# Pairing tiles 2 and 3 into block products, block sums of W on GpSimd, row sums of W by transpose and transfers

### What is the reference?

```python
h = gelu(cond_128 @ W0 + b0); h = gelu(h @ W1 + b1)
att = softmax(h @ W2 + b2)                              # 32 x 8
agg_w = einsum('bk,koi->boi', att, weight)              # a 64 x 64 matrix for each batch
agg_b = att @ bias_k
c = einsum('boi,bih->boh', agg_w, x) + agg_b[:, :, None]
xf = c.reshape(-1, 1024)
probs = softmax(xf @ gate_W.T); top 2 of 8, normalised, scattered to w_dense
lora = einsum('ter,eor->to', einsum('td,erd->ter', xf, A) * (w_dense * 2.0)[:, :, None], B)
out = x + xf @ W_base.T + lora
```

### What does the change do?

J0 falls from 2 to 1, so that tiles 2 and 3 no longer take `step` on each engine but `pair` with its block products, as the first pair. All T sums are now made by GpSimd, as soon as W has been split. They are split into halves just before the first pair (T1) and within it (T2, T3, T4). S1 to S3 get memory of their own. The row sums of W are no longer put on diagonals: ACT adds them to columns 16 to 23 of the tile `bias`, one float32 matmul (`rows_up`) transposes bias and sums together, and transfers bring the sums to the rows of `b_lo` and, through DRAM, to all partitions of `w_sum`. The two `row_sums` matmuls, the three copies behind each of them and GpSimd's diagonals are gone. The late bias of tiles 0 and 1 and their stores now stand inside the first pair. The loads of W in natural layout have four buffers, not three. The sum for the gate columns moves to another bank, in front of the mixing matrices.

The diff, cut to its core:

```diff
 TS = 256
 ROW_HI, ROW_LO = 64, 96
-NAT = 3
+NAT = 4
+ROWS = TILES + KC
...
 c22 = over("c22", [P, WB], late_at + 4096)
-S_AT = {1: 5568, 2: 19328, 3: 9664, 4: 15232}
+S_AT = {4: 15232}
 s_hi = {n: over(f"s{n}_hi", [P, D // 2], late_at + at, F32R) for n, at in S_AT.items()}
 s_lo = {n: over(f"s{n}_lo", [P, D // 2], late_at + at + 2048, F32R) for n, at in S_AT.items()}
-zl_hi = over("zl_hi", [P, WB], late_at + S_AT[1], F32R)
-zl_lo = over("zl_lo", [P, WB], late_at + S_AT[1] + 1472, F32R)
+for n in (1, 2, 3):
+    s_hi[n] = sb(f"s{n}_hi", [P, D // 2], F32R)
+    s_lo[n] = sb(f"s{n}_lo", [P, D // 2], F32R)
+zl_hi = over("zl_hi", [P, WB], late_at + 5568, F32R)
+zl_lo = over("zl_lo", [P, WB], late_at + 5568 + 1472, F32R)
 small_at = late_at + 13760
...
 split2 = sb("split2", [P, 2, 2, ER], F32R)
-bias_t_hi = sb("bias_t_hi", [TILES, P], F32R)
-bias_t_lo = sb("bias_t_lo", [TILES, P], F32R)
+bias_t_hi = sb("bias_t_hi", [ROWS, P], F32R)
+bias_t_lo = sb("bias_t_lo", [ROWS, P], F32R)
+bias_t_32 = sb("bias_t_32", [ROWS, P])
+r_dram = nc.dram_tensor("row_sums", (KC, P), F32, kind="Internal").ap()
 z_ps = [ps(f"z_ps{g}") for g in range(G)]
...
 bank_z, bank_a, bank_b, bank_c = z_ps[0], z_ps[1], z_ps[2], s_ps
+bank_r = bank_b
 bank_f0 = t_ps
...
+    def spread_sums():
+        sp.wait_ge(main_done, 2 * G)
+        r_hi, r_lo = bias_t_hi[TILES:ROWS, :].bitcast(F32), bias_t_lo[TILES:ROWS, :].bitcast(F32)
+        for row, src in ((ROW_HI, r_hi), (ROW_HI + 1, r_hi), (ROW_LO, r_lo)):
+            sp.dma_start(b_lo[row:row + 1, :].bitcast(F32), src).then_inc(sums_spread, 16)
+    def share_sums():
+        sp.wait_ge(sums_out, 16)
+        sp.dma_start(w_sum[:, :], r_dram.rearrange("n c -> (n c)").partition_broadcast(P)).then_inc(sums_shared, 16)
     sp.wait_ge(bias_t_lo_ready, 1)
+    sp.wait_ge(rows_copied, 1)
+    sp.dma_start(r_dram, bias_t_32[TILES:ROWS, :]).then_inc(sums_out, 16)
+    spread_sums()
     step(0, 1, keep=True)
+    share_sums()
     step(1, 0, keep=True)
-    sp.wait_ge(x_lo_ready, 1)
-    load_xt(4, 0)
-    sp.wait_ge(x_lo_ready, 2)
-    load_xt(5, 1)
-    for t in range(2):
-        sp.wait_ge(late_biased, t + 1)
-        sp.dma_start(out_t[t], out_sb[:, t, :]).then_inc(out_stored[t], 16)
-    step(1, 1)
-    step(2, 0)
...
             load_xt(f + 2, 1)
+            if j == J0:
+                for t in range(2):
+                    sp.wait_ge(late_biased, t + 1)
+                    store(t, 0, D)
             for t, at in ((e, 3), (f, 6)):
...
-    def diagonal(n):
-        pool.wait_ge(r_step, n + 1)
-        nc.gpsimd.tensor_scalar(r_diag[:, n, :], ident[:, :], r_col[:, n:n + 1], None,
-                                ALU.mult).then_inc(diag_step, 1)
...
+    def t_sum(n, h):
+        a, b = {1: (8, 4), 3: (10, 8), 2: (10, 4), 4: (6, 10)}[n]
+        nc.gpsimd.tensor_tensor(piece(w_raw, T_RAW[n] + h), piece(w_raw, a + h), piece(w_raw, b + h),
+                                ALU.subtract).then_inc(t_add, 1)
     pool.wait_ge(row_zeroed, 1)
-    for n in range(KC):
-        diagonal(n)
+    pool.wait_ge(w_lo_ready, PIECES)
+    t_sum(1, 0)
+    t_sum(1, 1)
+    t_sum(3, 0)
+    t_sum(3, 1)
+    pool.wait_ge(t_add, 4)
+    t_sum(2, 0)
+    t_sum(2, 1)
+    pool.wait_ge(t_add, 6)
+    t_sum(4, 0)
+    t_sum(4, 1)
...
         nc.scalar.activation(w_nat[:, n % NAT, :], w_nat[:, n % NAT, :], ACT.Copy,
-                             accum_out=r_col[:, n:n + 1]).then_inc(r_step, 1)
-    def sum_copy(h):
-        act.wait_ge(sum_mm, h + 1)
-        act.wait_ge(main_done, 2 * G)
-        cols = x_half(h)
...
+    def rows_copy():
+        act.wait_ge(bias_t_mm, 1)
+        src = bank_r[0:ROWS, TS:TS + P]
+        nc.scalar.activation(bias_t_32[:, :], src, ACT.Copy).then_inc(rows_copied, 1)
+        nc.scalar.activation(bias_t_hi[:, :], src, ACT.Copy).then_inc(bias_t_hi_ready, 1)
...
+    act.wait_ge(t_add, 2)
+    t_high(1, 0)
+    t_high(1, 1)
     row_sum(4)
     row_sum(5)
-    row_sum(6)
-    step(1, 0, sums=True)
-    sum_copy(1)
-    step(1, 1)
...
             xx_high(j, 1)
-            t_high(3, 0)
-            t_high(3, 1)
+            act.wait_ge(t_add, 6)
+            t_high(2, 0)
+            t_high(2, 1)
+            row_sum(6)
+            row_sum(7)
         else:
...
         if first:
-            act.wait_ge(t_lo_ready, 6)
+            rows_copy()
             ss_high(q, 1)
...
         bb_high(2 * j + 1, 1)
-        if not first:
+        if first:
+            t_high(3, 0)
+            t_high(3, 1)
+            act.wait_ge(t_add, 8)
+            t_high(4, 0)
+            t_high(4, 1)
+        else:
             ss_high(q, 3)
...
         if first:
-            act.wait_ge(t_lo_ready, 8)
             ss_high(q, 3)
+            act.wait_ge(t_lo_ready, 6)
             ss_high(q, 4)
...
-    def row_low(h):
-        cols = x_half(h)
-        dve.wait_ge(row_hi_ready, 2 * h + 1)
-        dve.wait_ge(sum_ready, h + 1)
-        nc.vector.tensor_tensor(b_lo[ROW_LO:ROW_LO + 1, cols], s_ps[ROW_LO:ROW_LO + 1, :],
-                                b_lo[ROW_LO:ROW_LO + 1, cols].bitcast(F32),
-                                ALU.subtract).then_inc(row_lo_ready, 1)
+    def rows_low():
+        dve.wait_ge(bias_t_hi_ready, 1)
+        nc.vector.tensor_tensor(bias_t_lo[:, :], bias_t_32[:, :], bias_t_hi[:, :].bitcast(F32),
+                                ALU.subtract).then_inc(bias_t_lo_ready, 1)
...
     first_tile_out(2)
-    t_sum(1, 0)
-    t_sum(1, 1)
-    dve.wait_ge(t_add, 2)
-    step(1, 0, early=True)
-    step(1, 1, late=True)
+    t_low(1, 0)
+    t_low(1, 1)
...
             xx_low(1, 1)
-            t_low(4, 0)
-            t_low(4, 1)
+            t_low(2, 0)
+            t_low(2, 1)
         else:
...
         dve.wait_ge(xt_loaded[1], 16 * j)
+        if first:
+            dve.wait_ge(t_lo_ready, 4)
         ss_add(q, 1)
...
             bb_low(q, 2 * j, 0)
-            add_out(J0 - 1, 1)
-            t_low(3, 0)
-            t_low(3, 1)
+            rows_low()
+            add_out(J0 - 1, 1, first=True)
             ss_low(q, 2)
+            ss_low(q, 1)
             bb_low(q, 2 * j + 1, 1)
-            ss_low(q, 1)
         else:
...
         if first:
+            t_low(3, 0)
             zz_low(NO * q + 2, bank_c[:, 0:WIDTH[0]], 0)
+            t_low(3, 1)
         else:
...
         ss_add(q, 4)
-        ss_low(q, 4)
-        if not first:
+        if first:
+            t_low(4, 0)
+        else:
+            ss_low(q, 4)
             zz_low(NO * q + 2, bank_c[:, 0:WIDTH[0]], 0)
...
         u_step(u2, u2, bank_b)
+        if first:
+            t_low(4, 1)
         gating2(q, j, first)
...
         zz_low(NO * q + 3, bank_a[:, 0:WB], 1)
+        if first:
+            ss_low(q, 4)
+            dve.wait_ge(sums_shared, 16)
+            late_bias(0)
         if not last:
             xx_low(2 * q + 2, 0)
+        if first:
+            dve.wait_ge(evacuated, 2 * G)
+            late_bias(1)
         dve.wait_ge(p_done, NP * q + 6)
...
-    def row_sums(h):
...
-            row_sums(1)
-        o_group(t, parity, 1)
-        transpose_lora(t)
+    def rows_up():
+        pe.wait_ge(r_step, KC)
+        nc.tensor.matmul(bank_r[0:ROWS, TS:TS + P], bias[:, :], ident[:, :],
+                         start=True, stop=True).then_inc(bias_t_mm, 1)
...
     o_group(1, 1, 1)
-    pe.wait_ge(g_sum_ready, 1)
-    pe.wait_ge(bias_t_lo_ready, 1)
-    row_sums(0)
-    step(1, 0, sums=True)
-    step(1, 1, late=True)
...
             z_zero(0, range(HK))
+            transpose_lora(2 * J0 - 1)
             o_group(2 * J0 - 1, 1, 2)
+            z_zero(0, range(HK, KC))
             lora_groups(2 * J0 - 1)
-            z_zero(0, range(HK, KC))
         else:
...
         z_zero(1, range(HK))
+        if first:
+            rows_up()
         if not first:
...
         mixed(o_ps[0], 0, 0, 1 if first else NO * q)
-        pe.wait_ge(s_lo_ready, NS * q + 2)
-        if first:
-            pe.wait_ge(t_lo_ready, 8)
+        pe.wait_ge(s_lo_ready, NS * q + (1 if first else 2))
+        if first:
+            pe.wait_ge(t_lo_ready, 4)
+            pe.wait_ge(bias_t_hi_ready, 1)
         product(bank_b, s_part(2), t_part(2))
...
         mixed(bank_f0, 1, 0, NO * q + 2)
+        if first:
+            pe.wait_ge(s_lo_ready, NS * q + 2)
         product(bank_c, s_part(1), t_part(1), stop=False)
...
         pe.wait_ge(s_lo_ready, NS * q + 3)
+        if first:
+            pe.wait_ge(t_lo_ready, 6)
         product(bank_b, s_part(3), w_part(2, 0), stop=False)
...
         pe.wait_ge(u_done, NU * q + 2)
+        if first:
+            pe.wait_ge(t_lo_ready, 8)
         product(bank_b, x_part(1, 1), t_part(4), start=False)
```

More of the change, by code:

```diff
@@ L45 @@
 AGG_BANK = 2
-GS = 160
+GS = 256
 WB = 366
@@ L127, in build @@
         w_nat = sb("w_nat", [P, NAT, D])
-        w_sum = over("w_sum", [P, D], nat_at + 8192)
+        w_sum = over("w_sum", [P, D], nat_at + 4 * 3 * D)
```

(83 more changed lines are left out.)

### Where does the old version spend its time?

One profiled execution on the slowest core, in us unless ns is written; L12 is line 12 of the kernel. 1 busy time (PEld: TensorE's weight loads), 2 busy tenths in 40 slices (PEclk: granted clock), 3 DMA queues, 4 the chain that ended last, 5 costly groups with the idle time before them and its releaser, 6 DMA issues.

```text
span 239.4 us, 4133 instructions
## 1 busy us (share of the span) xinstructions
PE 234.2 (98%) x1382; PEld 228.9 (96%) x1382; DVE 177.1 (74%) x441; ACT 103.3 (43%) x228; POOL 9.0 (4%) x27
## 2 busy tenths in 40 slices
PE   8999999999999999999999999999999999999993
PEld 5899999999999999999999999999999999999993
DVE  3889866599999987795678765795678865885753
ACT  2598586836455314442254413442164323452120
POOL 4000034200000000000000000000000000000000
PEclk9999999999999999999999999999999999999998
DMA  6999958233440540058002740059001850055013
GB/s 186 404 403 304 409 186 292 100 117 147 178 176 0 178 177 0 3 204 322 0 3 80 271 177 0 0 176 321 30 0 49 271 206 0 1 174 178 3 56 119
DMA packets 12173, 35.31 MB, mean 148 GB/s; under 512 B 2560, under 2 KB 2944, under 8 KB 12160
## 3 DMA queue, kind: packets, MB, share of 16 engines
q1 hardware_dynamic: 12160, 35.15, 41.3%
HBM read 26.73 MB, written 8.39 MB: 147 GB/s over the span
## 4 chain that ended last, share of the span: by engine, by line
PE 81%; DVE 9%; DMA 3%; ACT 3%; issue 1%; SPq 1%; DVEq 0%; ACTq 0%
PE z_ps L1363 8%; PE z_ps L1365 8%; PE z_ps L1364 8%; PE s_ps L1340 3%; PE z_ps L1340 3%; PE z_ps L1339 3%; PE z_ps L1341 3%; PE s_ps L1339 3%; PE s_ps L1341 3%; PE s_ps L1364 3%; PE s_ps L1363 3%; PE s_ps L1365 3%; PE z_ps L1158 3%; PE z_ps L1159 3%; PE z_ps L1160 3%; DMA xt_raw<-xt_in 2%
## 5 line engine op out<-in xcount | busy, mean ns | idle before, releaser
L1158 PE MATMUL z_ps<-w_hi,xt_hi 128*128 128x366 f32 (+1 forms) x80 | 27.1, 338 | 0.0
L1159 PE MATMUL z_ps<-w_lo,xt_hi 128*128 128x366 f32 (+1 forms) x80 | 26.4, 330 | 0.0
L1160 PE MATMUL z_ps<-w_hi,xt_lo 128*128 128x366 f32 (+1 forms) x80 | 26.4, 330 | 0.0
L621 ACT ACTIVATE s_hi<-s_raw 128x512 fp32r<-128x512 f32 x24 | 15.0, 629 | 18.9 <-DVE s_raw L971 18.3
L975 DVE TENSOR_TENSOR s_lo<-s_raw,s_hi 128x512 fp32r<-128x512 f32 x24 | 16.1, 689 | 4.5 <-ACT s_hi L621 4.2
L617 ACT ACTIVATE z_hi<-z_ps 128x364 fp32r<-128x364 f32 (+1 forms) x12 | 5.7, 476 | 27.7 <-PE z_ps L1365 21.8
L1052 DVE TENSOR_TENSOR u<-u,z_ps 128x366 f32<-128x366 f32 x18 | 9.6, 534 | 9.5 <-PE z_ps L1365 9.5
L980 DVE TENSOR_TENSOR xt_lo<-xt_raw,xt_hi 128x1024 fp32r<-128x1024 f32 x11 | 13.4, 1222 | 3.6 <-ACT xt_hi L625 3.6
L1340 PE MATMUL s_ps<-w_lo,xt_hi 128*128 128x364 f32 x48 | 15.9, 331 | 0.0
L1339 PE MATMUL z_ps<-w_hi,xt_hi 128*128 128x364 f32 x48 | 15.9, 331 | 0.0
L1340 PE MATMUL z_ps<-w_lo,xt_hi 128*128 128x364 f32 x48 | 15.9, 331 | 0.0
(11 more groups left out here) (239 smaller groups left out, 673.6 us busy)
## 6 DMA issues: line engine op xcount, KB each, us to landing
x_nat<-x_in SPq DMA_DIRECT2D x16, 512.0 KB, 4.1
xt_raw<-xt_in SPq DMA_DIRECT2D x14, 512.0 KB, 4.1
out<-out_sb SPq DMA_DIRECT2D x14, 512.0 KB, 2.9
w_nat<-wn_in SPq DMA_DIRECT2D x8, 512.0 KB, 4.6
w_raw<-wext_in SPq DMA_DIRECT2D x8, 366.0 KB, 9.0
w_raw<-wext_in SPq DMA_DIRECT2D x4, 364.0 KB, 5.7
xt_raw<-xt_in SPq DMA_DIRECT2D x4, 256.0 KB, 4.9
out<-out_sb SPq DMA_DIRECT2D x2, 329.0 KB, 2.4
```

Of the source, the lines that this page charges most:

```text
L621: nc.scalar.activation(s_hi[n][:, :], s_raw[n % 2 if n != 4 else 1][:, :], ACT.Copy).then_inc(s_hi_ready, 1)
L1158: nc.tensor.matmul(dst, hi, w_cols(w_hi, g, k), start=(k == 0), stop=False)
L1159: nc.tensor.matmul(dst, hi, w_cols(w_lo, g, k), start=False, stop=False)
L1160: last = nc.tensor.matmul(dst, lo, w_cols(w_hi, g, k), start=False, stop=(k == KC - 1))
```

### How long did it take before?

| what | value |
|---|---|
| median of 3 | 241.25 us (240.57 to 243.03) |
| the profiled execution | 241.1 us, span 239.4 us |
| PE busy | 234.2 us, 98% of the span, 1382 matmuls |
| DVE busy | 177.1 us, 74% |
| ACT busy | 103.3 us, 43% |
| GpSimd (POOL) busy | 9.0 us; its eight 128x128 products with a column take 787 ns on average |
| granted TensorE clock | 0.997 of full speed |
| shares of the chain that ended last | PE 81%, DVE 9%, DMA 3%, ACT 3% |

### Faster or slower?

The edit cost 1.6% of the run time.

The changed kernel takes 245.21 us (245.06 to 245.47), against 241.08 us for the kernel before beside it: 1.016 times the time, 95% interval 1.013 to 1.018. It is slower by 4 us. The profiled execution took 245.06 us, its span is 243.3 us, against 239.4 before.

What follows compares the result with a forecast made beforehand. TensorE was taken to bound the kernel where the change acts, so removed matmuls come off the end unless new waits replace them: 241.25 - 3.7 saved + 2 of new waits = 239.5 us, range 237.6 to 241.9.

Steps and rivals of the forecast that it cites:

- the saving: On TensorE, 12 fewer z matmuls (2.0 us) and two row-sum matmuls gone (1.7 us), together about -3.7 us.
- GpSimd "should make its sums in time": GpSimd, running the sums of W from about 25 us on, was expected to finish them in time.
- the strongest way to end slower: GpSimd's sums, or VectorE slowed beside them, delay the T2 split, `rows_up` and all behind by 5 us, giving 242.6 us.
- a result slower by over 1%: The whole kernel ending over 1% slower than before, given chance 0.10.
- the squeeze of the first pair: Work beside TensorE squeezed from some 53 us into one pair of about 27 us; new waits about 2 us, once.
- the first u step: In the first pair, at 86.52 us before and just in time for TensorE, expected about 1 us late.
- the second tile's mixing, gating and the next u step: In the first pair: mixing waits some 0.6 us for its low half; gating and next u step add 0.5 us or so each.

### Why was the prediction wrong?

**The main cause.** The changed kernel took 245.21 us where 239.5 was forecast, because of GpSimd's sums of W. Each of the eight takes 1.88 us on average. While they run, a small VectorE operation with two operands in SBUF lasts as long as what is left of the GpSimd instruction, and so did one cast and one product with a column. Five such operations in gating of tile 0 (the chain that turns the gate columns into the scaled LoRA input) rose from about 0.2 to 1.7 us each, the two low halves of the mixing block from 0.47 to 2.59 us together. VectorE's chain ran late, TensorE stood idle for 4.28 us ahead of the transpose of tile 0's LoRA input, and the first pair started 6.9 us late (45.78 against 38.87 us). Without the sums the changed kernel took 238.22 us, 7.0 us less. With nothing but the sums moved to GpSimd the old kernel took 248.08 us, 6.8 us more. Both sides of the comparison give the same price.

**What was right: the saving.** Twelve matmuls fewer (2.0 us) and two row-sum matmuls fewer (1.7 us) were forecast at 3.7 us. The kernel without GpSimd's sums was 3.1 us faster than the one before (ratio 0.987, 0.985 to 0.988), and it still had one new wait of 0.48 us in the first pair. So the saving is there, to within 0.3 us. The changed kernel's own times fit it: 6.9 us late, less 3.7 us, plus 0.56 us of that wait, makes 3.8 us, and the span grew by 3.9 us.

**What was wrong: GpSimd "should make its sums in time".** They were made in time, by 39.7 us, and nothing ever waited for them. But VectorE paid for it. The step that failed looked only at when their results were needed, not at what they do to VectorE in the 15 us that they run. The forecast did name VectorE slowed beside GpSimd as the strongest way to end slower, but priced it at 5 us in the pair, behind the T2 split. That gave 242.6 us, already above its own range of 237.6 to 241.9, and a result slower by over 1% got one chance in ten. The hold came before the pair, in gating of tile 0 from 26.50 us on, and cost 7.0 us. The gating chain was the place to look: many short operations, each behind the one before, with the LoRA transpose right behind them. Its slack against TensorE in the kernel before was 3.6 us (ready at 27.60, used at 31.26 us), and it lost 7.4 us. The trace before had a sign of it. GpSimd's product of 128 columns, 0.60 us alone, lasted 1.71 us beside two sums of VectorE (38.66 to 40.40 us), and 0.96 us beside a subtraction of two SBUF operands on VectorE:

```profile
39.08 1.71 POOL L452 TENSOR_SCALAR r_diag<-ident,r_col 128x128 f32<-128x128 f32 x1 [2.39 <-ACT w_nat L500]
40.77 0.60 POOL L452 TENSOR_SCALAR r_diag<-ident,r_col 128x128 f32<-128x128 f32 x1
```

The Trainium skill, in "SBUF — State Buffer", section "SBUF: two separate sides", says that VectorE and GpSimd share a pair of ports under an exclusive lock, that whichever starts first has it for its whole instruction while the other is blocked, and that a VectorE operation with two SBUF inputs takes part in this when the GpSimd operation reads SBUF. The traces agree: 1.7 us for 8 columns beside sums of 732 columns, 0.5 to 0.6 us beside sums of 183 columns, 0.7 to 0.8 us beside copies of 0.79 us. They agree in the other direction too: VectorE's `b_lo` (1024 columns, two SBUF operands) started at 35.11, when a sum ended, kept its 1.21 us, and the sum recorded from 35.19 on lasted 2.75 us in place of 1.76. So for a small VectorE operation the loss is counted in GpSimd instructions, not in its own elements.

**What was over-priced: the squeeze of the first pair.** The forecast put about 2 us of new waits into the pair. It was 0.56 us in the changed kernel and 0.48 us with the sums left out, in both at the first u step (an addition on VectorE behind the block products), which had been forecast as late by 1 us. The waits forecast for the second tile's mixing, gating and the next u step did not come.

**The clock.** Behind the idle 4.28 us TensorE ran at half clock, 1.2 GHz, up to 41.4 us (granted clock 0.50 at 36 to 40 us), and matmuls started 0.30 us apart, not 0.17. It is tempting to add its 2.8 us (10.45 us of work from the transpose to the pair, against 7.61) to the 4.28 us of idle time as a cause of its own. The run with 19 matmuls put into the wait speaks against that. There the clock stayed full, and TensorE still could start tile 1's first mixing only at 41.58 us, against 41.75, since VectorE was no sooner ready. The drop then came later, and the kernel took 246.79 us. The executions of the changed kernel say the same: two with a mean granted clock of 0.983 and 0.985 took 245.47 and 245.06 us, two with 0.993 took 245.31 and 245.11 us. Without VectorE's delay there is neither the idle time nor the drop: mean granted clock 0.997 to 0.999 in the kernel without the sums. Where no other engine's delay hides it, the lower clock does go with a longer time. With the 19 matmuls put in, three executions at 0.989 to 0.992 took 246.70 to 246.90 us, and one at 0.996 took 245.25, the time of the changed kernel. With the sums in quarters the executions at 0.989 to 0.991 took about 1.6 us more than those at 0.996 to 1.000.

**What stays open.** No placement of the sums that keeps the saving was found, and only one on VectorE was tried. There, with two of them and the T1 halves ahead of tile 1's last low half, the kernel took 245.18 us: no VectorE operation was held, but TensorE waited 2.83 us at the pair's start and fell to half clock behind it. In quarters on GpSimd it took 241.66 us. The time of 238.22 us is that of a kernel that leaves the sums out, and is a bound, not an offer.

### What carries over to other kernels?

Before moving work to GpSimd, read what VectorE does in the same stretch. A chain of short VectorE operations of the held kinds lost up to one whole GpSimd instruction at each of them. So estimate the price as the number of links times the length of the GpSimd instruction, less the slack of the chain. Shorter GpSimd instructions cut the price of a link, but they run for longer in all. Whether the moved results are ready in time is only half of the question. Where TensorE has gone idle, find out when the engine that it waits for next would have been ready, before counting the slower clock as a second loss.

### What did the hardware show beside that?

- Not every VectorE operation is held. Beside running sums, subtractions that read one operand from PSUM kept their time: two `z_lo` in 0.97 us at 36.25 us, between operations that were held. The gating operations on PSUM and `w_gate` kept 0.2 to 0.3 us. So did the search for the top 2 and the work on single columns, though they stay in SBUF: a scaling in 0.15 us and a reciprocal in 0.14 us, both while the first sum ran. Small operations with two SBUF operands were held, and so were two with one tile operand: the CAST (1.74 us) and the product with a column (1.70 us). What sets the cast and that product apart from the work on single columns, no run here shows.
- GpSimd's sum of 732 columns with two inputs takes 1.76 us (median, 1.88 us on average), its copy of the same columns 0.79 us, and VectorE's sum 0.9 us. Cut into sums of 183 columns the mean is 0.78 us, and the 32 of them need 23.6 us in place of 15.0, so cutting lengthens the time in which VectorE is exposed.
- In the profiled executions the lower clock followed idle times of TensorE of 1.82, 2.34, 2.83, 3.66 and 4.28 us, in five of these kernels, and did not follow those of 0.48 and 0.56 us.
